# A two-layer convolution on eight cores: own buffers for three chunks of the last pair, a ring of four for the shifted copy, and another place for the last statistics products

## The chip, the cores and the metric

The kernel runs on the 8 cores of one Trainium2 chip; each core takes 8 of the 64 images and no core waits for another. The time is device microseconds of the slowest core. The kernel before took 239.2 us in the median of three runs (238.41 to 240.93).

## What is computed

Two layers, each of which adds to its input a convolution of the normalised input. Layer 0's convolution takes each channel from a place that is shifted by a few rows and columns of its own (up to 3, many channels by nothing) and mixes the channels by a 64x64 matrix; layer 1's is a plain 64x64 mix of channels.

```python
x_padded = jnp.pad(x, ((0, 0), (0, 0), (P, P), (P, P)))
sampled = x_padded[:, c_idx[:, None, None], h_idx[:, :, None], w_idx[:, None, :]]
out = jnp.einsum('bchw,co->bohw', sampled, weight) + bias[None, :, None, None]
...
x = x + _L0_conv_ref(_gn(x), L0_conv_weight, L0_conv_bias, L0_conv_offsets)
x = x + _L1_conv_ref(_gn(x), L1_conv_weights)
```

`_gn` is a group norm: mean and variance over groups of two channels and the whole 112x112 plane of an image. x is 64x64x112x112 float32, so each layer's weights for an image depend on a pass over all of that image.

## The kernel before

**Tiling.** Two images make a pair: 128 partitions (64 channels x 2) and 12544 columns. A core has four pairs. A pair is cut into 7 chunks of 1792 columns (896 KB, the unit of loads, gathers and most stores), 14 groups of 896 columns (two PSUM banks, the unit of an evacuation) and 28 pieces of 448 (one matmul). There are three buffers for pairs, `pairs0` to `pairs2`, so pair 3 is loaded into `pairs0`, chunk by chunk, as pair 0's chunks are stored. Both layers write their results over the pair in its buffer.

**The shifted copy.** Layer 0 needs each channel from a shifted place. POOL issues, for every chunk, an indirect DMA that reads the shifted channels from HBM into `shifted0` to `shifted6` (L395). It reads the input again; channels with no shift are skipped. VectorE then overwrites the edges, where the shift runs out of the plane, with the channel's mean (`edge`, L645 and L649).

**Matmuls.** TensorE runs four 64x64 tiles at a time. Two take the plain part of layer 0 (L795, L796, weights `w_plain` with the identity in them), two the shifted part of the group before (L750, L751) or half of a layer 1 group (L770, L771). A "duo" is two groups of layer 1, one for each half of the array. Pair n's layer 1 duos are spread over the loop of pair n + 1 and later by the table `DUOS_AFTER`; the last nine duos (two of pair 2, `leftover`, and the seven of pair 3, `last`) stand at the end.

**PSUM.** Layer 0's groups use `slot0` and `slot1` (pair 0 has all four slots), layer 1's `l1_slot0` and `l1_slot1`. The small products of the statistics ("stats" and "mean" of each chain) take a turn in the two layer 1 slots, in the list `turns`; who takes a slot waits for whoever had it two turns before (`wait_turn`).

**Chains.** Layer 0's weights of pair n come from VectorE's `bn_stats` over all 28 pieces (L554), then a chain of small steps between VectorE, TensorE and ScalarE (`x_group_stats`, `x_variance`, `x_root`, `x_weights`, `x_mean_product`, `x_bias`). Layer 1's come from sums that the layer 0 evacuations leave behind and from squares that ScalarE adds up (L411); its chain is `x1_...` with the same names.

**Who evacuates.** Layer 0's groups are evacuated by VectorE (L656), some by ScalarE (L429, table `GROUPS_BY_SCALAR`); layer 1's by ScalarE (L422), in part by VectorE (L662). Each engine's queue is in order. The order is written out by hand in the loops over n and g of each engine; `STATS_AFTER` says after which group of pair n VectorE takes how many pieces of pair n + 1's statistics.

**Queues of transfers.** SP issues all loads and stores in order: pair 0's loads; pair 1's, once the first gather of pair 0 has landed; pair 2's, once the last gather of pair 0 has landed. Then, for pair 3, store and load alternate: the load of chunk j stands two stores behind the store of chunk j and waits until that has landed (`stored`). Then come the other stores. POOL's gathers of pair n wait for chunk 4 (pair 1: chunk 5) of that pair's loads, and gather j waits until the matmuls of chunk j of pair n - 1 have read `shifted` j.

## Time and profile before

| | |
|---|---|
| median of three runs | 239.2 us (238.41 to 240.93) |
| the profiled execution | 242.07 us, slowest core's span 240.3 us |
| spans of the cores | 233.3 to 240.3 us |
| TensorE matmul busy | 165.2 us, 69% |
| VectorE busy | 161.7 us, 67% |
| ScalarE busy | 111.7 us, 46% |
| DMA | 69.15 MB in 13267 packets, mean 288 GB/s |
| loads and stores (SP's queue), gathers (POOL's queue) | 51.63 MB, 17.27 MB |

Busy times overlap, since a core's engines work side by side; what counts is who waits for whom. The span goes from the first to the last instruction of a core. A row of the timeline gives the start in us, the duration in us, engine, line, operation, output and input, and in square brackets how long the engine had stood idle before it and what ended that. For a DMA the row is its issue; when it lands is told by what waits for it, or by a line "DMA to landing".

### The profile page before, as it was taken

To read this page: it belongs to the slowest core of one execution; us is meant where nothing else is said; L and a number is where in the kernel's file an instruction comes from. 1 tells how busy PE (TensorE), PEld (TensorE's weight loads), DVE (VectorE), ACT (ScalarE), POOL (GpSimd) and SP (SyncE) were. 2 spreads that over 40 slices of the span, in tenths; PEclk is the share of its full clock that TensorE was granted. 3 is DMA by queue.
4 is the path that set the end of the run, shared out by engine and by line. 5 is a ranking of instruction groups with operands and counts; after the bars stand their busy time and mean duration, and the time that the engine had idled before them with its cause. 6 is when DMAs were issued, how large, how long until landed. Compare 5 with 4: busy or idle time off the path is not lost. (4 is left out here: it accounts for less than half of the span.)

```text
span 240.3 us, 3968 instructions; the slowest of 8 cores (233.3 to 240.3 us)
## 1 busy us (share of the span) xinstructions
PE 165.2 (69%) x1516; PEld 83.0 (35%) x1516; DVE 161.7 (67%) x398; ACT 111.7 (46%) x145; POOL 41.6 (17%) x49
## 2 busy tenths in 40 slices
PE   0130059997128998988899959667999999689200
PEld 0020025552014544433336423223656544236100
DVE  3998952799973488996567858944596887427300
ACT  2020002999400598876537673472145666546300
POOL 8931720000730031111100003511000000000000
PEclk9999999999555999999999988995899999799955
DMA  5999999999999999999999779999984549598996
GB/s 70 289 328 327 315 308 323 337 334 329 322 341 333 335 321 335 336 283 320 286 333 323 299 227 266 313 306 359 341 281 143 194 116 282 197 254 258 309 322 217
DMA packets 13267, 69.15 MB, mean 288 GB/s; under 512 B 3032, under 2 KB 3160, under 8 KB 13248
## 3 DMA queue, kind: packets, MB, share of 16 engines
q1 hardware_dynamic: 9056, 51.63, 67.2%
q0 software_dynamic: 4032, 17.27, 22.7%
q8 instruction: 12, 0.20, 0.3%
q14 instruction: 7, 0.06, 0.1%
q10 hardware_dynamic: 160, 0.00, 0.0%
HBM read 51.63 MB, written 25.69 MB: 322 GB/s over the span
## 5 line engine op out<-in xcount | busy, mean ns | idle before, releaser
L795 PE MATMUL slot<-pairs,w_plain 64*64 64x448 f32 x200 | 89.4, 577 | 6.9 <-DVE pairs L656 6.9
L796 PE MATMUL slot<-pairs,w_plain 64*64 64x448 f32 x200 | 89.5, 578 | 0.0
L750 PE MATMUL slot<-shifted,w_swapped 64*64 64x448 f32 x200 | 86.8, 560 | 1.7 <-remote 1.5
L751 PE MATMUL slot<-shifted,w_swapped 64*64 64x448 f32 x200 | 87.3, 563 | 0.0
L770 PE MATMUL l_slot<-pairs,w_scaled 64*64 64x448 f32 x200 | 78.9, 567 | 0.5 <-ACT pairs L422 0.5
L771 PE MATMUL l_slot<-pairs,w_scaled 64*64 64x448 f32 x200 | 78.8, 566 | 0.0
L656 DVE TENSOR_SCALAR_CACHE_REDUCE pairs<-slot,bias 128x896 f32<-128x896 f32 x39 | 44.7, 1147 | 30.8 <-PE slot L751 30.2
L554 DVE BATCH_NORM_STATS2 bn<-pairs 128x6 f32<-128x448 f32 x112 | 61.9, 614 | 4.1 <-DMA pairs<-in_x 4.0
L411 ACT ACTIVATE square_out<-pairs,shift_guess 128x1792 bf16<-128x1792 f32 (+1 forms) x32 | 51.2, 1599 | 22.7 <-DVE pairs L656 21.7
L395 POOL DMA_INDIRECT shifted<-in_x,index x28 | 27.9, 995 | 120.9 <-DMA pairs<-in_x 58.6
L422 ACT ACTIVATE pairs<-l_slot,bias 128x896 f32<-128x896 f32 x39 | 37.7, 993 | 20.6 <-PE l_slot L771 20.6
L795 PEld LDWEIGHTS slot<-pairs,w_plain 64*64 64x64 f32 x200 | 25.2, 140 | 37.8 <-DVE pairs L656 20.4
L770 PEld LDWEIGHTS l_slot<-pairs,w_scaled 64*64 64x64 f32 x200 | 25.5, 140 | 17.3 <-issue 9.7
L750 PEld LDWEIGHTS slot<-shifted,w_swapped 64*64 64x64 f32 x200 | 23.8, 137 | 19.7 <-issue 14.2
L796 PEld LDWEIGHTS slot<-pairs,w_plain 64*64 64x64 f32 x200 | 25.2, 140 | 0.0
L771 PEld LDWEIGHTS l_slot<-pairs,w_scaled 64*64 64x64 f32 x200 | 25.2, 140 | 0.0
L751 PEld LDWEIGHTS slot<-shifted,w_swapped 64*64 64x64 f32 x200 | 23.9, 136 | 0.0
L429 ACT ACTIVATE pairs<-slot,bias 128x896 f32<-128x896 f32 x11 | 11.1, 1005 | 16.3 <-PE slot L751 12.8
L662 DVE TENSOR_SCALAR pairs<-l_slot,bias 128x896 f32<-128x896 f32 x11 | 12.6, 1150 | 4.4 <-PE l_slot L771 4.4
L827 PE MATMUL l_slot<-moments,group_mean 64*64 64x3 f32 x16 | 1.3, 228 | 16.9 <-DVE moments L559 16.0
L439 ACT ACTIVATE x_small<-x_small 128x2 f32<-128x2 f32 x4 | 0.8, 204 | 22.8 <-DVE x_small L580 22.8
L382 POOL MEMSET shifted<- 128x1792 f32 x7 | 11.0, 1627 | 0.0
(112 smaller groups left out, 172.5 us busy)
## 6 DMA issues: line engine op xcount, KB each, us to landing
pairs<-in_x SPq DMA_DIRECT2D x28, 896.0 KB, 18.5
out<-pairs SPq DMA_DIRECT2D x28, 448.0 KB, 6.7
out<-pairs SPq DMA_DIRECT2D x12, 896.0 KB, 7.5
out<-pairs SPq DMA_DIRECT2D x8, 224.0 KB, 3.6
shifted<-in_x,index POOLq DMA_INDIRECT x28, 20.2
params<-in_parameters SPq DMA_DIRECT2D x2, 119.5 KB, 3.2
offs<-in_offsets ACTq DMA_DIRECT2D x2, 0.5 KB, 2.5
```

What stands on the lines that cost most here:

```text
L395: nc.gpsimd.indirect_dma_start(shifted[j][:], None, x_elements, bass.IndirectOffsetOnAxis(ap=index[:, n, j:j + 1], axis=0), bounds_check=S ...
L411: nc.scalar.activation(square_out[:, 0:(end - first) * GROUP], pair(n)[:, first * GROUP:end * GROUP], ACT.Square, bias=shift_guess[:, n % ...
L422: nc.scalar.activation(pieces_of(pair(n), g), l1_slot_of(t), ACT.Identity, bias=bias1[:, n % 2, side:side + 1]).then_inc(l1_evacuated, 1)
L554: return V.bn_stats(bn[:, k, :], pair(n)[:, k * PIECE:(k + 1) * PIECE])
L656: V.tensor_scalar(pieces_of(pair(n), g), slot_of(t), bias0[:, n % 2, :], None, ALU.add, ALU.add, accum_out=x1_sums[:, n % 2, 0, g:g + 1]). ...
L662: V.tensor_scalar(pieces_of(pair(n), g), l1_slot_of(t), bias1[:, n % 2, 1:2], None, ALU.add).then_inc(l1_added, 1)
L750: nc.tensor.matmul(into[HIGH, :], weight[LOW, :], piece[LOW, :], start=False, stop=True)
L751: ins = nc.tensor.matmul(into[LOW, :], weight[HIGH, :], piece[HIGH, :], start=False, stop=True)
L770: nc.tensor.matmul(into[to_low, :], weight[LOW, :], piece[LOW, :], start=True, stop=True)
L771: ins = nc.tensor.matmul(into[to_high, :], weight[HIGH, :], piece[HIGH, :], start=True, stop=True)
L795: nc.tensor.matmul(into[LOW, :], weight[LOW, :], piece[LOW, :], start=True, stop=False)
L796: ins = nc.tensor.matmul(into[HIGH, :], weight[HIGH, :], piece[HIGH, :], start=True, stop=False)
```

## The change

Three things change.

1. Pair 3's chunks 0 to 2 get buffers of their own (`spare0` to `spare2`), in all that reads or writes them (`columns_of`). Their loads follow pair 2's loads on SP with no wait. Pair 0's stores of chunks 3 to 6 now stand ahead of those of chunks 0 to 2, and the loads of pair 3's chunks 3 to 6 come between them.
2. The space comes from the shifted copy: four buffers in a ring instead of seven. The gather of chunk j of pair n uses buffer (7n + j) mod 4 and waits for the matmuls of the chunk four before it. VectorE mends the edges one chunk ahead instead of two.
3. The "stats" and "mean" products of the last chain (layer 1 of pair 3) leave the list `turns` and lie in layer 0's `slot0` and `slot1`; the first products of layer 1 that use those slots then wait for the chain's bias too.

```diff
-        shifted = [sb(f"shifted{j}", [P, CHUNK]) for j in range(CHUNKS)]
+        shifted = [sb(f"shifted{j}", [P, CHUNK]) for j in range(SHIFTED)]
+        spare = [sb(f"spare{j}", [P, CHUNK]) for j in range(SPARE)]
...
+        def has_spare(n, j):
+            return n >= PAIR_BUFS and j < SPARE
+
+        def columns_of(n, first, end):
+
+            j = first // CHUNK
+            if has_spare(n, j):
+                return spare[j][:, first - j * CHUNK:end - j * CHUNK]
+            return pair(n)[:, first:end]
...
+        def shifted_chunk(n, j):
+            return shifted[(n * CHUNKS + j) % SHIFTED]
...
         for d in leftover:
             turns += [("group", t) for t in duo_groups(d)]
-            if d == leftover[0]:
-                turns.append(("stats", x1_chain(PAIRS - 1)))
-        turns.append(("mean", x1_chain(PAIRS - 1)))
+
...
         def wait_turn(engine, turn):
 
+            if turn not in turns:
+                wait_l0_out(engine, TOTAL - 1)
+                return
...
         def stats_bank(kind, number):
+            if (kind, number) not in turns:
+                return slots[("stats", "mean").index(kind)][:, 0, :]
             return turn_slot((kind, number))[:, 0, :]
...
-                if n >= PAIR_BUFS:
+                if n >= PAIR_BUFS and not has_spare(n, j):
...
-            for n in range(PAIR_BUFS, PAIRS):
-                for j in range(CHUNKS + STORES_AHEAD):
-                    if j < CHUNKS:
-                        store(n - PAIR_BUFS, j)
-                    if j >= STORES_AHEAD:
-                        load(n, j - STORES_AHEAD)
-            for n in range(PAIRS - PAIR_BUFS, PAIRS):
+
+            for j in range(SPARE):
+                load(PAIRS - 1, j)
+            for j in range(SPARE, CHUNKS + STORES_AHEAD):
+                if j < CHUNKS:
+                    store(0, j)
+                if j >= SPARE + STORES_AHEAD:
+                    load(PAIRS - 1, j - STORES_AHEAD)
+            for j in range(SPARE):
+                store(0, j)
+            for n in range(1, PAIRS):
...
-            for j in range(CHUNKS):
+            for j in range(SHIFTED):
                 nc.gpsimd.memset(shifted[j][:], 0.0).then_inc(shifted_cleared, 1)
...
-                    if n > 0:
-                        pool.wait_ge(l0_filled, (n - 1) * GROUPS + (j + 1) * CHUNK_GROUPS)
+                    if n * CHUNKS + j >= SHIFTED:
+
+                        pool.wait_ge(l0_filled, (n * CHUNKS + j - SHIFTED + 1) * CHUNK_GROUPS)
...
-                    if g % CHUNK_GROUPS == 0 and 2 <= g // CHUNK_GROUPS + 2 < CHUNKS:
-                        edge(n, g // CHUNK_GROUPS + 2)
+                    if g % CHUNK_GROUPS == 0 and g // CHUNK_GROUPS + 1 < CHUNKS:
+                        edge(n, g // CHUNK_GROUPS + 1)
...
                         wait_l0_out(pe, TOTAL - 1)
+                        pe.wait_ge(bias_ready, x1_chain(PAIRS - 1) + 1)
```

On POOL, the gathers of pair 0 and the first of pair 1, before; what stands in brackets is what the instruction waits for (`l0_filled` counts groups whose layer 0 matmuls are done):

```order
L395 DMA shifted3<-in_x,index 128x1792
L395 DMA shifted4<-in_x,index 128x1792
L395 DMA shifted5<-in_x,index 128x1792
L395 DMA shifted6<-in_x,index 128x1792
L395 DMA shifted0<-in_x,index 128x1792 [waits l0_filled,x_loaded1_5,index_ready]
L395 DMA shifted1<-in_x,index 128x1792 [waits l0_filled]
```

and now:

```order
L422 DMA shifted3<-in_x,index 128x1792
L422 DMA shifted0<-in_x,index 128x1792 [waits l0_filled]
L422 DMA shifted1<-in_x,index 128x1792 [waits l0_filled]
L422 DMA shifted2<-in_x,index 128x1792 [waits l0_filled]
L422 DMA shifted3<-in_x,index 128x1792 [waits l0_filled,x_loaded1_5,index_ready]
L422 DMA shifted0<-in_x,index 128x1792 [waits l0_filled]
```

The gathers of pair 0's chunks 4 to 6 had no wait; now each waits for matmuls of the same pair.

On VectorE, in the loop of pair 0 from its group 4 to its group 8, before (L656 evacuates a group of layer 0; L649 mends a chunk; BN_STATS are statistics of pair 1):

```order
L656 TENSOR_SCALAR pairs0,x1_sums<-slot0,bias0 128x896 [waits l0_filled]
L649 COPY_PREDICATED shifted4<-col_mask,x_stats 128x16x2x3 [waits gathered4]
L656 TENSOR_SCALAR pairs0,x1_sums<-l1_slot0,bias0 128x896 [waits l0_filled]
L649 COPY_PREDICATED shifted5<-col_mask,x_stats 128x16x2x3 [waits gathered5]
L554 BN_STATS bn<-pairs1 128x6 [waits x_loaded1_1]
L554 BN_STATS bn<-pairs1 128x6 x3
L656 TENSOR_SCALAR pairs0,x1_sums<-slot0,bias0 128x896 [waits l0_filled]
```

and now:

```order
L683 TENSOR_SCALAR pairs0,x1_sums<-slot0,bias0 128x896 [waits l0_filled]
L676 COPY_PREDICATED shifted3<-col_mask,x_stats 128x16x2x3 [waits gathered3]
L683 TENSOR_SCALAR pairs0,x1_sums<-l1_slot0,bias0 128x896 [waits l0_filled]
L676 COPY_PREDICATED shifted0<-col_mask,x_stats 128x16x2x3 [waits gathered4]
L581 BN_STATS bn<-pairs1 128x6 [waits x_loaded1_1]
L581 BN_STATS bn<-pairs1 128x6 x3
L683 TENSOR_SCALAR pairs0,x1_sums<-slot0,bias0 128x896 [waits l0_filled]
```

The mending of each chunk has moved one even group later. On SP, what follows pair 2's loads now, up to the last load:

```order
L353 DMA spare2<-in_x 128x1792
L362 DMA out<-pairs0 64x1792 [waits l1_evacuated]
L363 DMA out<-pairs0 64x1792
L360 DMA out<-pairs0 128x1792 [waits l1_evacuated]
L362 DMA out<-pairs0 64x1792 [waits l1_evacuated]
L363 DMA out<-pairs0 64x1792
L353 DMA pairs0<-in_x 128x1792 [waits stored0_3]
L360 DMA out<-pairs0 128x896 [waits l1_evacuated]
L362 DMA out<-pairs0 64x896
L363 DMA out<-pairs0 64x896
L353 DMA pairs0<-in_x 128x1792 [waits stored0_4]
```

Before, the first three stores of pair 0 and the loads behind them stood ahead of these.

## Rows read from the trace of the kernel before

**Rows 1.** The page: the span; DMA share by slice; a row of the issues.

```profile
span 240.3 us, 3968 instructions; the slowest of 8 cores (233.3 to 240.3 us)
...
DMA  5999999999999999999999779999984549598996
...
pairs<-in_x SPq DMA_DIRECT2D x28, 896.0 KB, 18.5
```

**Rows 2.** The spans of the cores, with the mean granted clock.

```profile
core 6: 236.3 us, clock 0.922
```

**Rows 3.** A stretch: busy of PE, PEld, DVE, ACT, POOL; granted clock, DMA share, GB/s.

```profile
140.00:150.00 10.00, 7.38 (x58) 2.58 (x50) 7.33 (x15) 4.64 (x7) 1.97 (x2) 0.83 0.89 259
```

**Rows 4.** Timelines of ScalarE (first row) and VectorE in pair 0's loop.

```profile
40.55 1.01 ACT L429 ACTIVATE pairs<-slot,bias 128x896 f32<-128x896 f32 x1 [8.61 <-PE slot L751]
...
49.14 0.30 DVE L649 COPY_PREDICATED shifted<-col_mask,x_stats 128x96 f32<-128x96 int32 x1
...
52.89 0.54 DVE L645 COPY_PREDICATED shifted<-row_mask,x_stats 128x336 f32<-128x336 int32 x1 [0.32 <-DMA shifted<-in_x,index]
...
55.76 1.14 DVE L656 TENSOR_SCALAR_CACHE_REDUCE pairs<-l_slot,bias 128x896 f32<-128x896 f32 x1
...
60.00 3.26 DVE L554 BATCH_NORM_STATS2 bn<-pairs 128x6 f32<-128x448 f32 x6
```

**Rows 5.** Timelines of VectorE and TensorE in pair 2's loop.

```profile
141.66 0.63 DVE L554 BATCH_NORM_STATS2 bn<-pairs 128x6 f32<-128x448 f32 x1 [2.62 <-DMA pairs<-in_x]
143.41 1.00 PE L795 MATMUL slot<-pairs,w_plain 64*64 64x448 f32 x1 [2.55 <-DVE pairs L656]
```

**Rows 6.** Timelines of TensorE and (second row) ScalarE in the tail.

```profile
206.96 0.28 PE L842 MATMUL l_slot<-x_totals,group_share 64*64 64x2 f32 x4 [1.87 <-ACT pairs L422]
211.06 1.90 ACT L422 ACTIVATE pairs<-l_slot,bias 128x896 f32<-128x896 f32 x2 [2.34 <-PE l_slot L771]
212.22 0.28 PE L874 MATMUL l_slot<-x_stats,w_scaled 64*64 64x1 f32 x4 [0.68 <-ACT pairs L422]
213.11 0.56 PE L770 MATMUL l_slot<-pairs,w_scaled 64*64 64x448 f32 x1 [0.28 <-ACT pairs L422]
```

**Rows 7.** VectorE's waits for loads, 116 to 160 us: cores 4, 1, 0.

```profile
DVE bn L554 <- DMA pairs<-in_x: 3.1, 2, 2.6
DVE bn L554 <- DMA pairs<-in_x: 3.6, 2, 2.4
DVE bn L554 <- DMA pairs<-in_x: 0.3, 1, 0.3
```

**Rows 8.** Timeline of SP's queue: pair 1's loads, pair 0's stores.

```profile
29.76 4.23 SPq L332 DMA_DIRECT2D pairs<-in_x  x7
...
99.46 0.47 SPq L340 DMA_DIRECT2D out<-pairs  x1
...
109.81 0.60 SPq L341 DMA_DIRECT2D out<-pairs  x1
```

**Rows 9.** Timeline of POOL: gathers of pairs 0, 1 and 2.

```profile
22.68 1.18 POOL L395 DMA_INDIRECT shifted<-in_x,index  x1 [8.32 <-issue]
...
26.76 0.99 POOL L395 DMA_INDIRECT shifted<-in_x,index  x1 [0.30 <-issue]
...
30.64 0.99 POOL L395 DMA_INDIRECT shifted<-in_x,index  x1 [0.30 <-issue]
...
61.06 0.99 POOL L395 DMA_INDIRECT shifted<-in_x,index  x1 [0.30 <-issue]
...
84.67 0.99 POOL L395 DMA_INDIRECT shifted<-in_x,index  x1 [16.15 <-PE slot L751]
```

**Rows 10.** The gather issued at 26.76 alone: its line of landing.

```profile
DMA to landing us min/median/max: 11.3/11.3/11.3
```

**Rows 11.** Timeline of VectorE around pair 1: mending chunk 1, after group 6.

```profile
75.33 0.30 DVE L649 COPY_PREDICATED shifted<-col_mask,x_stats 128x96 f32<-128x96 int32 x1 [1.30 <-DMA shifted<-in_x,index]
...
96.05 0.30 DVE L649 COPY_PREDICATED shifted<-col_mask,x_stats 128x96 f32<-128x96 int32 x1
```

48 lines of the change are left out of this document (25 added, 23 removed).

## The prediction

> **What bounds the kernel now.** First the page: the span is 240.3 us, and the digits of the DMA engines read 9 from the second slice to the 23rd, then fall to 7, and from 180 us to 4 or 5 [rows 1]. So for three quarters of the time the DMA engines are full, and any transfer that is asked for comes late. Then the spans of the cores: core 4, the one profiled, ends at 240.3 us [rows 1], the next, core 6, at 236.3 [rows 2]; core 4 has trouble that the others don't. The stretches of ten microseconds show where: from 140 us the DMA share is 0.89, and the granted clock 0.83 of the full 2.4 GHz [rows 3].
>
> I call layer 0 of pair n, with what lies beside it, "stage n": stage 0 ends at about 60 us, stage 1 at 116, stage 2 at 164. In each, VectorE takes the group out of PSUM, mends the edges of a shifted chunk, and computes statistics of the next pair, all in one queue. In stage 0 it is what bounds: from 49 us on it goes from the mending of one chunk to the next, with one wait of 0.32 us, for the gather of chunk 6, and its last statistics follow at 60.00 without a gap [rows 4]. The weights of pair 1 hang on those statistics.
>
> In stage 2 of core 4, VectorE waits for loads of pair 3, 2.62 us at the longest. TensorE then stands 2.55 us behind it and starts again with matmuls of 1.00 us where a warm one takes 0.56 [rows 5, 6]. Core 4 waited 3.1 us for loads in this stage, core 1 3.6, core 0 0.3 [rows 7]: this stall is in some cores only. The tail has its own chain [rows 6].
>
> **What the change does, and its cost.**
>
> (a) Loads of pair 3. Chunks 0 to 2 follow pair 2's loads at once, and chunks 3 to 6 stand ahead of the stores of chunks 0 to 2. The load of chunk 3 then waits for one store, not for four and their queue. The store of chunk 3 goes out at about 99.5 us at the latest and its load behind that of chunk 5, at about 110 [rows 8]; even at the 18.5 us that the page gives a load [rows 1] it is there at 129, and VectorE asks for it at 139 (141.66 less 2.62 [rows 5]). So the waits of core 4 go: 3.1 us of VectorE, and of the slow clock 0.17 x 10 = 1.7 us. That is 4.8 us on core 4, and 0.3 on a core such as 0. What the next slowest core is then bounded by does not change: core 6 stays at 236.3. From the runs' median, whose slowest core I can't see, I take 2.0 us off (between 0.3 and 4.8). What is made late is the stores of chunks 0 to 2 of pair 0: nothing waits for them but the stores behind them, and from 180 us on the engines have room [rows 1].
>
> (b) The ring of four. Here a gather may only start when the matmuls of the chunk four before it are done. Before, all seven gathers of pair 0 were issued from 22.68 to 30.64 us [rows 9]. Now chunks 4, 5 and 6 wait for chunks 0, 1 and 2 of the same pair, and stage 0 takes one every 3 to 4 us. The group that ends chunk 0 is filled when ScalarE takes it, at 40.55 [rows 4], so gather 4 is issued near 40.8. How long does one gather take that has nothing ahead in its own queue? No row shows it for this stretch, so I bound it. Below: the first of pair 0, issued at 22.68, released SP's next load at 29.76: 7.1 us, with one load left in the other queue. Above: the second of pair 1, issued at 61.06, landed when VectorE's wait ended at 75.33: 14.3 us, behind another gather [rows 8, 9, 11]. Gathers in a row under full queues land (52.9 - 38.1) / 3 = 4.9 us apart, where 38.1 is 26.76 + 11.3 and 52.9 ends a wait of VectorE [rows 4, 9, 10]. So the first of pair 1 landed at 70.4; issues are 1.3 us apart (22.68 to 30.64 in six steps), so it was issued at 59.8 and took 10.6 us. It met a full load queue. At 40.8 the seven loads of pair 1, queued from 29.76 [rows 8], are in the way too; I take 10.6.
>
> Gather 4 lands at 51.4. VectorE now needs it after group 6, at 49.14 [rows 4] (the new order mends one chunk ahead, not two): 2.3 us late. Then 0.2 of mending, 2.2 of statistics, 1.1 of evacuation: at 54.9 it wants chunk 5, which lands 4.9 after chunk 4, at 56.3: 1.4 us late. After 3.5 us more, at 59.8, it wants chunk 6, due at 61.2 at the latest. In the old order the same place was reached at 56.9 (55.76 and 1.14 [rows 4]). So the stage ends 2.9 to 4.3 us later; I take 3.5. With the lower bound (7.1 us) it is 0.3, with the upper (14.3) about 7. The cover that fails is the old early issue. Behind VectorE's mending stand the evacuations and the statistics, and behind those TensorE and the start of pair 1: all moves by the full amount. Pair 2's loads wait for gather 6 and go later too, but pair 1's loads fill the engines until about 60.
>
> The Trainium skill (DMA: Bandwidth & Descriptors, section "Anatomy of one DMA — SWDGE (gpsimd) path") fits such a DMA as 2.0 us plus bytes / 436e3. By that a gather of 917 KB takes an estimated 4.1 us and the cost here is nothing; the rows above show more than that at every gather, so I go by the rows. A gather that quick is rival 1.
>
> (c) Stages 1 to 3 with the ring. The end of chunk 0 of pair 1, which now releases gather 4 of pair 1, released the first gather of pair 2 before, issued at 84.67 [rows 9]. Chunk 4 is wanted after group 6, at 96.05 [rows 11]. That is 11.4 us against 10.6: just in time, with 0.8 us to spare. Chunks there take 4.9 us, as long as a gather, so chunks 5 and 6 follow in step. I put it at 0. Stages 2 and 3 have the same lead and emptier queues: 0.
>
> (d) POOL clears four chunks instead of seven before the diagonals: hidden under pair 0's loads, 0.
>
> (e) The last chain. The statistics' products of pair 3 go to layer 0's slots and needn't wait for ScalarE to free one: 1.87 us on TensorE at 206.96. But the next steps meet other waits: the root on ScalarE stands behind two evacuations, and the second group of the next duo needs the second of these slots, so that duo still ends near 211. The mean's product then goes 0.7 us earlier than at 212.22, and the first product of the last seven duos waits for the evacuation that starts at 211.06 and not for the bias: it may start at 212.0 instead of 213.11, its partner at about 213.0 [rows 6]. Gain between 0.1 and 1.8 us; I take 0.8. The last stores wait for these groups and follow.
>
> **Sum.** On the profile: core 4 240.3 + 3.5 - 4.8 - 0.8 = 238.2, core 6 236.3 + 3.5 - 0.8 = 239.0, which is then the slowest. The execution took 242.07 us, 1.8 above its longest span, so 240.8. But it lies 2.9 us above the median of 239.2, on which a forecast must stand: 239.2 + 3.5 - 2.0 - 0.8 = 239.9 us.
>
> **Rivals.**
> 1. *A lone gather is quick.* For it: 7.1 us at pair 0's first. Against: a full load queue at 40 us. Then (b) costs 0.3: 239.2 + 0.3 - 2.0 - 0.8 = 236.7, and 234 if the slowest core is one like core 4. This side is faster.
> 2. *The ring is late in stage 1 too.* It decides once a lone gather takes more than 11.4 us. For it: the gathers of that stage share the engines with ten queued loads instead of seven, and the pair's second took 14.3. At 13 us it is 1.6 us late there, and stage 0 loses 2.4 more than I sum: 239.9 + 4.0 = 243.9. This is slower.
> 3. *The loads of pair 3 do not get early enough.* SP runs its queue in order, and the load of chunk 4 stands behind the stores of chunk 6, which wait for the last group of stage 1. If store and load take over 18 us each as now, chunk 6 comes at 155 as before, (a) gives nothing, and it is 239.9 + 2.0 = 241.9. Against: three stores fewer ahead of them. It would be inside the range.
>
> **How the numbers follow.** Forecast (the lateness in stage 0 eats what (a) and (e) give) 0.43; rival 1 0.25; rival 2 0.24; rival 3 0.08. About 1% is what a measurement can tell: 236.8 to 241.6 is "no change". Faster: 0.19 of rival 1 and 0.06 of the forecast, where its slowest core is like core 4: 0.25. Slower: rival 2's 0.24, and 0.06 where the others run high: 0.30. The rest is 0.45. The range goes from rival 1's middle, 235.0, to a little above rival 2's 243.9, 244.5. The forecast's own range is 237.5 to 242.
>
> **What would show it.** VectorE's rows of stage 0: a wait of 2 to 3 us for a gather at chunk 4, about 1 at chunks 5 and 6; its first evacuation of pair 1 some 3.5 us later. POOL: gather 4 issued near 41 us. Stage 2: no wait for loads in any core. TensorE: statistics' products at the tail within 0.5 us of the last square. If the gathers land in 7 us, (b) is wrong and the time falls; if edges wait in stage 1, rival 2 is on.

## The result and the profile after

The changed kernel takes 244.77 us (median of 10 runs, 241.98 to 246.19), the kernel before 240.16 us on the same chip (median of 10 runs). The ratio is 1.016, with a 95% interval from 1.011 to 1.021: the change makes the kernel 1.6% slower. (A ratio is taken over the undisturbed runs alone, so it can rest on fewer of them than the median; the profiled executions of the kernel before and of e11 were disturbed ones.) Set on the 239.2 us from which the forecast started, that is 243.1 us. The forecast was 239.9, no change: it is 3.2 us too low. Set so, the measured time lies inside the stated range (235.0 to 244.5) and outside the forecast's own (237.5 to 242).

The profiled execution took 244.96 us. Its page, to be read against [rows 1]:

```profile
span 243.2 us, 3965 instructions; the slowest of 8 cores (234.8 to 243.2 us)
...
DMA  5999999998999999878999999999798858599995
...
pairs<-in_x SPq DMA_DIRECT2D x25, 896.0 KB, 16.2
...
spare<-in_x SPq DMA_DIRECT2D x3, 896.0 KB, 29.6
```

The DMA engines are still full almost everywhere, but there is a new dip in slices 17 to 19, from 97 to 115 us. Three loads of pair 3 now stand ahead of the first stores. The spans of the cores, to be read against [rows 2]:

```profile
core 4: 237.7 us, clock 0.938
...
core 6: 243.2 us, clock 0.924
```

Core 4, slowest before, is 2.6 us better. Core 6 is 6.9 us worse. So a comparison of two slowest cores would mix two things, and I use the mean over the eight cores instead. The mark for the end of a stage is VectorE's writing of `w0_swapped`, the weights of the next pair. Here are the second such row of the timeline of core 6, first of the kernel before, then of the kernel after:

```profile
73.15 0.25 DVE L593 TENSOR_SCALAR w_swapped<-w_moved,x_small 128x64 f32<-128x64 f32 x1
```

```profile
79.12 0.25 DVE L620 TENSOR_SCALAR w_swapped<-w_moved,x_small 128x64 f32<-128x64 f32 x1
```

The table is worked out from such rows: for each core the end of each of the four writings, the end of the last writing of `w1_scaled` (the weights of the last chain), and the last instruction, then the mean over eight cores. "Stage 3" runs from the fourth writing of `w0_swapped` to the last of `w1_scaled`, the tail from there to the end. One profiled execution of each kernel stands in it. The standard deviation over the cores is 0.1 to 0.6 us in stages 0 and 1 (1.0 in stage 0 of e11), 0.4 to 1.9 in stage 2, and 0.4 to 1.7 behind it.

| Kernel | start | stage 0 | stage 1 | stage 2 | stage 3 | tail | end |
|---|---|---|---|---|---|---|---|
| before | 33.1 | 39.8 | 41.7 | 45.3 | 45.3 | 30.5 | 235.6 |
| after | 33.3 | 44.9 | 42.2 | 45.2 | 43.5 | 29.6 | 238.7 |
| e1, last chain alone | 33.9 | 39.7 | 41.8 | 46.3 | 44.0 | 29.7 | 235.5 |
| e3, ring of four alone | 33.8 | 45.2 | 42.2 | 46.4 | 44.7 | 29.6 | 241.9 |
| e4, pair 0 borrows buffers | 33.8 | 41.2 | 42.0 | 44.2 | 43.8 | 30.0 | 235.1 |
| e6, late stores | 33.3 | 44.9 | 42.0 | 44.0 | 44.8 | 30.6 | 239.7 |
| e8, old last chain | 33.4 | 45.0 | 42.1 | 45.2 | 44.4 | 29.3 | 239.5 |
| e9, order of mending alone | 33.5 | 40.8 | 42.1 | 45.0 | 45.1 | 29.8 | 236.3 |
| e10, e4 and old mending in pair 0 | 34.0 | 39.7 | 42.4 | 44.6 | 43.8 | 29.8 | 234.3 |
| e11, the same with a ring of five | 33.6 | 39.9 | 42.5 | 43.6 | 43.2 | 29.9 | 232.6 |
| e12, the same with a ring of six | 33.1 | 39.9 | 42.4 | 43.8 | 43.5 | 29.8 | 232.6 |

The first two lines say where the 3.1 us went: 5.1 us lost in stage 0 and 0.5 in stage 1, nothing gained in stage 2, 1.8 gained in stage 3 and 0.9 in the tail, and 0.2 lost at the start.

Two of these differences need care. The tail's 0.9 us are not the new last chain's: e3, e8 and e9 keep the old one and have tails of 29.3 to 29.8 us too. Most likely it is this one execution of the kernel before that is long there. The ratio of the runs agrees, as by it the loss is 3.9 us (0.016 x 240.16) and not 3.1. And stage 3 goes by the granted clock. It takes 42.6 to 42.8 us in the four cores of the kernel after that had 1.00 all through it, and 44.2 to 44.3 in the other four, which had 0.96. No core of the kernel before had 1.00: 44.9 to 46.4 us at 0.90 to 0.99. With the old last chain (e8) the three cores with 1.00 take 43.4 to 43.6. So at equal clock the new chain is worth 0.8 us. The other 1.0 of the 1.8 goes mostly with the clock; cores 2 and 3 of the kernel before, at 0.99 and 0.98, also waited 3.6 and 5.1 us for gathers there.

**Stage 0.** The timeline of VectorE in core 6, against [rows 4]:

```profile
52.86 0.30 DVE L676 COPY_PREDICATED shifted<-col_mask,x_stats 128x96 f32<-128x96 int32 x1 [2.05 <-DMA shifted<-in_x,index]
...
58.05 0.30 DVE L676 COPY_PREDICATED shifted<-col_mask,x_stats 128x96 f32<-128x96 int32 x1 [1.75 <-DMA shifted<-in_x,index]
...
61.86 0.53 DVE L672 COPY_PREDICATED shifted<-row_mask,x_stats 128x336 f32<-128x336 int32 x1
...
69.83 0.18 DVE L633 TENSOR_REDUCE x_totals<-x_sums 128x2 f32<-128x28 f32 x1 [0.63 <-ACT square_out L438]
```

VectorE stands 2.05 us before it can mend chunk 4 and 1.75 us before chunk 5; chunk 6 is there in time. Then, at the end of the stage, it waits 0.63 us for ScalarE, which runs late too. GpSimd's timeline has the cause, against [rows 9]:

```profile
42.16 0.99 POOL L422 DMA_INDIRECT shifted<-in_x,index  x1 [14.70 <-PE slot L776]
45.38 0.99 POOL L422 DMA_INDIRECT shifted<-in_x,index  x1 [2.24 <-PE l_slot L776]
48.58 0.99 POOL L422 DMA_INDIRECT shifted<-in_x,index  x1 [2.21 <-PE slot L776]
```

Gather 4 leaves at 42.16 and lets VectorE go on at 52.86: 10.7 us. VectorE was ready for it at 52.86 - 2.05 = 50.81. The ring gives a lead of 8.65 us to a transfer that takes 10.7. Over the eight cores these waits add up to 2.8 to 4.0 us, 3.5 in the mean.

**Stage 2.** No core waits for a load any more; before, cores 1, 3 and 4 did, for over 3 us each. But VectorE now stands here (core 6), behind a gather that GpSimd issued at 136.05:

```profile
152.17 0.29 DVE L676 COPY_PREDICATED shifted<-col_mask,x_stats 128x96 f32<-128x96 int32 x1 [3.51 <-DMA shifted<-in_x,index]
```

```profile
136.05 0.99 POOL L422 DMA_INDIRECT shifted<-in_x,index  x1 [3.65 <-PE slot L776]
```

That gather took 16.1 us (152.17 - 136.05), and VectorE was ready for it 12.6 us after its issue (152.17 - 3.51 - 136.05). Just ahead of it, at 133 to 136 us, SyncE has issued the deferred stores of pair 0's chunks 0 to 2. Two rows of its timeline:

```profile
133.89 0.47 SPq L362 DMA_DIRECT2D out<-pairs  x1
134.42 0.64 SPq L363 DMA_DIRECT2D out<-pairs  x1
```

Waits for gathers in this stage are 3.5, 2.4, 2.4, 1.8, 1.5 and 0.7 us in six cores and none in two, 1.5 in the mean. The waits for loads in the kernel before were 1.3 in the mean. One has taken the place of the other.

**The tail.** Timelines of TensorE and ScalarE in core 6, against [rows 6]:

```profile
208.84 0.28 PE L868 MATMUL slot<-x_totals,group_share 64*64 64x2 f32 x4 [1.10 <-DVE x_totals L633]
...
212.62 0.56 PE L796 MATMUL l_slot<-spare,w_scaled 64*64 64x448 f32 x1
```

```profile
211.47 1.91 ACT L449 ACTIVATE pairs<-l_slot,bias 128x896 f32<-128x896 f32 x2 [0.85 <-PE l_slot L797]
```

The statistics' product no longer waits 1.87 us for ScalarE but 1.10 us for the totals themselves, and from it to the first product of the last seven duos it is 3.8 us now, 6.15 before. That product follows the evacuation that ScalarE starts at 211.47, as forecast.

### The profile page after: what moved, and what is told of

The parts are those of the page before. It is cut to its first block, busy times and chain, and to the rows that moved or that the text cites. A ratio compares the mean times of both kernels' runs of the same rounds, so it can differ in the third digit from the quotient of the medians.

```text
span 243.2 us, 3965 instructions; the slowest of 8 cores (234.8 to 243.2 us)
## 1 busy us (share of the span) xinstructions
PE 165.2 (68%) x1516; PEld 78.9 (32%) x1516; DVE 159.6 (66%) x398; ACT 112.1 (46%) x145; POOL 36.9 (15%) x46
## 3 DMA queue, kind: packets, MB, share of 16 engines
q0 software_dynamic: 4032, 17.27, 22.8%
## 4 chain that ended last, share of the span: by engine, by line
PE 46%; DMA 20%; DVE 18%; ACT 3%; issue 3%; SPq 2%; ACTq 0%; POOLq 0%; DVEq 0%
PE slot L821 14%; DMA shifted<-in_x,index 12%; PE slot L775 11%; PE l_slot L796 10%; DMA pairs<-in_x 8%; DVE bn L581 7%; DVE pairs L683 5%; PE l_slot L775 2%; ACT square_out L438 2%; PE slot L796 2%; SPq L353 2%; DVE moments L585 2%; PE l_slot L885 1%; PE l_slot L797 1%; PE slot L822 1%
## 5 line engine op out<-in xcount | busy, mean ns | idle before, releaser
L775 PE MATMUL slot<-shifted,w_swapped 64*64 64x448 f32 x200 | 85.5, 553 | 3.6 <-DVE shifted L676 3.4
L776 PE MATMUL slot<-shifted,w_swapped 64*64 64x448 f32 x200 | 85.9, 555 | 0.0
L821 PE MATMUL slot<-pairs,w_plain 64*64 64x448 f32 x176 | 80.3, 585 | 5.4 <-DVE pairs L683 5.4
L822 PE MATMUL slot<-pairs,w_plain 64*64 64x448 f32 x176 | 80.5, 587 | 0.0
L796 PE MATMUL l_slot<-pairs,w_scaled 64*64 64x448 f32 x188 | 76.8, 550 | 0.1
L797 PE MATMUL l_slot<-pairs,w_scaled 64*64 64x448 f32 x188 | 76.9, 550 | 0.0
L581 DVE BATCH_NORM_STATS2 bn<-pairs 128x6 f32<-128x448 f32 x100 | 55.1, 612 | 2.5 <-DMA pairs<-in_x 2.3
L683 DVE TENSOR_SCALAR_CACHE_REDUCE pairs<-slot,bias 128x896 f32<-128x896 f32 x33 | 37.8, 1147 | 27.0 <-PE slot L776 24.0
L438 ACT ACTIVATE square_out<-pairs,shift_guess 128x1792 bf16<-128x1792 f32 (+1 forms) x29 | 45.8, 1580 | 18.4 <-DVE pairs L683 17.3
L449 ACT ACTIVATE pairs<-l_slot,bias 128x896 f32<-128x896 f32 x37 | 35.7, 994 | 12.8 <-PE l_slot L797 12.8
L821 PEld LDWEIGHTS slot<-pairs,w_plain 64*64 64x64 f32 x176 | 22.4, 142 | 32.7 <-DVE pairs L683 17.2
L796 PEld LDWEIGHTS l_slot<-pairs,w_scaled 64*64 64x64 f32 x188 | 23.5, 136 | 16.6 <-issue 9.2
L797 PEld LDWEIGHTS l_slot<-pairs,w_scaled 64*64 64x64 f32 x188 | 23.5, 136 | 0.0
L822 PEld LDWEIGHTS slot<-pairs,w_plain 64*64 64x64 f32 x176 | 22.4, 142 | 0.0
L676 DVE COPY_PREDICATED shifted<-col_mask,x_stats 128x96 f32<-128x96 int32 x28 | 8.3, 295 | 7.7 <-DMA shifted<-in_x,index 7.3
## 6 DMA issues: line engine op xcount, KB each, us to landing
spare<-in_x SPq DMA_DIRECT2D x3, 896.0 KB, 29.6
```

Of the source, the lines that this page charges most:

```text
L438: nc.scalar.activation(square_out[:, 0:(end - first) * GROUP], columns_of(n, first * GROUP, end * GROUP), ACT.Square, bias=shift_guess[:, ...
L449: nc.scalar.activation(group_of(n, g), l1_slot_of(t), ACT.Identity, bias=bias1[:, n % 2, side:side + 1]).then_inc(l1_evacuated, 1)
L581: return V.bn_stats(bn[:, k, :], columns_of(n, k * PIECE, (k + 1) * PIECE))
L683: V.tensor_scalar(group_of(n, g), slot_of(t), bias0[:, n % 2, :], None, ALU.add, ALU.add, accum_out=x1_sums[:, n % 2, 0, g:g + 1]).then_in ...
L775: nc.tensor.matmul(into[HIGH, :], weight[LOW, :], piece[LOW, :], start=False, stop=True)
L776: ins = nc.tensor.matmul(into[LOW, :], weight[HIGH, :], piece[HIGH, :], start=False, stop=True)
```

## The experiments

The theory behind them: the loss lies in stage 0, where gathers 4 to 6 of pair 0 can only be issued when chunks 0 to 2 have been used. The rivals: the loss comes from the new order of loads and stores, or the gathers are slow by nature, or something else in the change costs the time.

**e1: the last chain alone, in the kernel before.**

```diff
-            if d == leftover[0]:
-                turns.append(("stats", x1_chain(PAIRS - 1)))
-        turns.append(("mean", x1_chain(PAIRS - 1)))
...
+            if (kind, number) not in turns:
+                return slots[("stats", "mean").index(kind)][:, 0, :]
```

> The kernel before with the third part alone: the last chain's products lie in layer 0's slots. Theory: this part gains about 2 us (ratio 0.990 to 0.994), since in the changed kernel TensorE went from the last square to the first product of the last seven duos in 4.0 us where it took 7.2, and did so with a warm clock. Rival: the last stores are bound by their transfers, and an earlier chain gains under 0.5 us (ratio 0.998 to 1.002).

Measured: 240.88 us against 241.25, ratio 0.9973 (0.994 to 1.0006), about 0.65 us. It lies between the two expectations, near the 0.8 that the prediction took, but the interval reaches "no gain". Stage 3 is 1.3 us and the tail 0.8 us shorter than before in the table. Stage 2 is 1.0 longer in this execution, which nothing in the edit touches; I take it for the noise of this stage, whose standard deviation over the cores is 1.7 us.

**e2: pair 0's gathers issued as late as the ring issues them, seven buffers kept, and pair 0 mended one chunk ahead.**

```diff
+                    elif j >= 4:
+                        pool.wait_ge(l0_filled, (j - 3) * CHUNK_GROUPS)
```

> The kernel before, with all its seven shifted buffers and its order of loads and stores; only the gathers of pair 0's chunks 4 to 6 wait, as in the ring, for the matmuls of chunks 0 to 2, and pair 0's edges are mended one chunk ahead. Theory: the whole loss is here, 4 to 5 us (ratio 1.017 to 1.021), with waits of VectorE for gathers 4 and 5 of about 2 us each. Rival, the loss comes from the new order of loads and stores and from later stages: this kernel takes as long as before (0.998 to 1.003), because a lone gather is taken up again by pair 1's loads.

Measured: 250.76 us (median of 6, 244.49 to 252.77); the times scatter too much for a ratio. The loss is there and is larger than that of the ring itself (e3). In stage 0, 46.7 us long in the mean, VectorE waits 3.2 to 4.5 us for gathers, as in the kernel after. But in cores 4 to 7 one more wait, of 1.7 to 2.3 us, stands at the last evacuation, as here in the timeline of core 4, with a releaser that the trace calls remote (TensorE in core 7):

```profile
67.51 1.15 DVE L658 TENSOR_SCALAR_CACHE_REDUCE pairs<-slot,bias 128x896 f32<-128x896 f32 x1 [1.91 <-remote]
```

Core 5 has 2.28 us there. The group was late, and why is not settled. So e2 shows that late gathers and the later mending, in pair 0 alone, are enough to lose several microseconds. It doesn't part the two, and its size is no measure.

**e3: the ring of four alone, for all pairs, with the mending order that goes with it; SyncE's order and the last chain of the kernel before.**

```diff
-        shifted = [sb(f"shifted{j}", [P, CHUNK]) for j in range(CHUNKS)]
+        shifted = [sb(f"shifted{j}", [P, CHUNK]) for j in range(SHIFTED)]
...
+                    if n * CHUNKS + j >= SHIFTED:
+                        pool.wait_ge(l0_filled, (n * CHUNKS + j - SHIFTED + 1) * CHUNK_GROUPS)
```

> The kernel before with the ring of four for all pairs and the mending one chunk ahead, but no buffers of pair 3's own, the old order of stores and loads, and the old tail. Theory: 5 to 6 us over before (ratio 1.021 to 1.027): the loss of stage 0 and up to 1 us of gathers that come late in stage 2. If the order of loads and stores were the cause of the gathers' lateness in stage 2, VectorE waits for none there, and some cores wait for loads of pair 3, as before.

Measured: 245.94 us, ratio 1.0216 (1.0176 to 1.0255). The ring with its mending order loses 2.2%, no less than the whole change (1.6%; the intervals overlap). Stage 0 is 45.2 us, as after. Stage 2 is told by the waits of VectorE in core 1:

```profile
DVE bn L558 <- DMA pairs<-in_x: 5.5, 1, 5.5
...
DVE shifted L653 <- DMA shifted<-in_x,index: 0.3, 1, 0.3
```

With the old order of loads and stores all eight cores wait for loads there (2.2 us in the mean), and none for a gather by more than 0.3. So the waits for gathers in stage 2 of the kernel after come from the new order of SyncE's queue together with the ring, not from the ring alone.

**e4: the kernel after, but pair 0's chunks 4 to 6 are gathered into the three spare buffers, which stand empty until pair 3's loads.** The ring then starts with pair 1, and each of pair 3's early loads waits until its buffer has been used.

```diff
-            return shifted[(n * CHUNKS + j) % SHIFTED]
+            if n == 0:
+                return (shifted + spare)[j]
+            return shifted[((n - 1) * CHUNKS + j) % SHIFTED]
```

> The changed kernel, but pair 0's chunks 4 to 6 are gathered into the three buffers that pair 3's first chunks will need only later, so all seven gathers of pair 0 are issued at once again and the ring begins with pair 1. Theory: the 5 us of stage 0 come back: 4 to 5 us under the changed kernel, about 239.5 (ratio to before 0.990 to 1.000), and VectorE waits for no gather over 0.5 us before pair 1. Rival, the lateness only moves on because the engines are full: under 2 us are gained on the changed kernel (ratio to before over 1.008).

Measured: 240.5 us, ratio 0.9958 (0.9921 to 0.9995). The waits for gathers in stage 0 are gone in every core, and stage 0 falls from 45.2 (e3) or 44.9 (after) to 41.2 us. So late gathers in pair 0 cost 4.0 us or a little less. Two things are left over. Stage 0 is still 1.4 us longer than before. And in stage 2 core 3 still waits 3.8 us for gathers, four others 0.3 to 1.2. TensorE's weight loads show the first, in core 5, from 37 to 64 us:

```profile
PEld slot L780 <- DVE spare L681: 2.2, 2, 1.5
PEld l_slot L780 <- DVE shifted L681: 1.1, 2, 0.8
PEld l_slot L780 <- DVE spare L681: 0.9, 1, 0.9
```

They wait for VectorE's mending (L681). In the kernel before no such wait stands in that stretch. This became e9.

**e5: the kernel after, with pair 1's loads 2 to 6 held back until gathers 4, 5 and 6 of pair 0 have landed, two loads for each of the first two and one for the last.**

```diff
+                    if n == 1 and j in (2, 4, 6):
+                        sp.wait_ge(gathered[j // 2 + 3], 16)
```

> The kernel after the change, but pair 1's loads no longer stand in the DMA queues in front of pair 0's late gathers: loads 2 and 3 wait until gather 4 of pair 0 has landed, 4 and 5 until gather 5, 6 until gather 6. Nothing of the computation is changed. It asks why the gather issued at 42.2 us lands 10.7 us later in the kernel after. Theory: a lone gather is short, and most of the 10.7 us is the full queue ahead of it (its first packet starts 4.7 us after the issue in a run with the same timing, and its packets then take 4.9 us beside the loads). Gathers 4 to 6 then land within 4 to 6 us of their issue, VectorE's two waits for them in stage 0 (2.1 and 1.8 us in core 6) shrink below 0.5 us each, and the end of stage 0 (second writing of w0_swapped) comes from 78.2 us to about 75. Pair 1's chunks come late instead, so the whole time may not gain; it is not what this run is for. Rival: the 10 us belong to the gather itself, issued alone by GpSimd. Then gathers 4 to 6 land 9 to 11 us after their issue as before and the waits stay at 1.5 to 2 us.

The line of landing of gather 4 in core 0, in the kernel after:

```profile
DMA to landing us min/median/max: 10.3/10.3/10.3
```

and in e5, with VectorE's mending of chunks 4 and 6 in the same core:

```profile
DMA to landing us min/median/max: 4.8/4.8/4.8
```

```profile
51.43 0.29 DVE L678 COPY_PREDICATED shifted<-col_mask,x_stats 128x96 f32<-128x96 int32 x1
...
61.73 0.53 DVE L674 COPY_PREDICATED shifted<-row_mask,x_stats 128x336 f32<-128x336 int32 x1 [3.52 <-DMA shifted<-in_x,index]
```

Gather 4 lands 4.8 us after its issue and no longer 10.3, gather 5 5.1 and no longer 12.1. Over the eight cores the trace's packets say the same: the first packet of gather 4 starts 4.6 us after the issue in the kernel after and 1.5 us here (medians). So over half of the 10 us are the loads in front of the gather, then beside it; without them it takes about 5 us. By the fit in the Trainium skill (DMA: Bandwidth & Descriptors, section "Anatomy of one DMA — SWDGE (gpsimd) path"), 2.0 us plus bytes / 436e3, a gather of a whole chunk of 917 KB takes an estimated 4.1 us. The trace comes near it here, with 4.8 us, and not in the kernel after, with 10.3. But unshifted channels are skipped: the 28 gathers moved 17.27 MB, 617 KB each in the mean. For that size the same fit of the Trainium skill gives an estimated 3.4 us, so 4.8 is 1.4 us above it.

The wait for chunk 4 is gone, but gather 6 meets the loads that were let go meanwhile, and its 3.52 us of wait are as much as the two in this core in the kernel after (1.69 and 1.59). Stage 0 doesn't come down to 75 us as expected (its end is 80.1, with 46.9 us the longest here), and the time is 245.56 us (2 runs; ratio 1.024, 1.016 to 1.032). The statement on the latency held; the one on stage 0 didn't, since the held loads only moved the queue to the next gather.

**e6: the kernel after, with the deferred stores of pair 0's chunks 0 to 2 behind pair 1's.**

```diff
-            for j in range(SPARE):
-                store(0, j)
             for n in range(1, PAIRS):
                 for j in range(CHUNKS):
+                    if n == 2 and j == 0:
+                        for i in range(SPARE):
+                            store(0, i)
```

> The kernel after the change, with one thing moved: SyncE issues the deferred stores of pair 0's chunks 0 to 2 behind those of pair 1 (at the start of pair 2's stores) and no longer at 133 to 136 us. It asks what makes VectorE wait for gathers in stage 2, where before it waited for loads. Theory: the stores of pair 0 issued at 133 to 135 us stand in the queues ahead of pair 2's gathers issued at 136 and 141 us (16 us to land). Without them these gathers land in 10 to 12 us, VectorE's waits for gathers in stage 2 (3.5, 2.4, 2.4, 1.8 us in cores 6, 0, 3, 2) fall below 0.5 us, and the time comes down by 1.5 to 2.5 us, to about 242.5. Rival: the gathers are late because the ring releases their buffers late and the queues are full anyway (loads of pair 3, stores of pair 1): the waits stay within 1 us of what they were and the time within 0.5 us.

Core 6's wait for gathers in stage 2 falls from 3.5 us to this row:

```profile
DVE shifted L677 <- DMA shifted<-in_x,index: 1.1, 2, 0.8
```

Over the cores it falls from 1.5 to 0.35 us in the mean (three cores keep 0.6 to 1.1, where under 0.5 was expected), and stage 2 from 45.2 to 44.0 us. In core 0 the gathers of pair 2's chunks 5 and 6 took 15.0 and 16.0 us in the kernel after and take 9.4 and 7.0 here. But the time does not fall: 246.27 us, ratio 1.0205 (1.0129 to 1.0281). Stage 3 is 1.3 us and the tail 1.0 us longer in the table. VectorE's waits for gathers are back in stage 3, 0.85 us in the mean and 2.7 in core 4, where the kernel after has none. That the moved stores cause them fits and was not tested. So the cause of the waits in stage 2 was named rightly, and the gain in time did not come.

**e7: e4 and e6 together.** (The edits are the two above.)

> Both repairs at once: pair 0's shifted chunks 4 to 6 are gathered into the three spare buffers (as in the run that lent them), and the stores of pair 0's chunks 0 to 2 go behind pair 1's. If the two losses are the two named, late gathers in stage 0 and a store burst ahead of the gathers in stage 2, this one has both gains of the new order and none of its costs: 238 to 239 us against 241 for before, ratio 0.985 to 0.995, with under 0.5 us of waits for gathers and for loads in stages 0 and 2. If the store burst costs nothing, it stays at the ratio of the run that lent the buffers alone, 0.996.

Measured: 240.47 us, ratio 0.9954 (0.9904 to 1.0004), the same as e4. Stage 2 is 43.9 us and no core waits more than 1.2 us for gathers, but nothing is left of it at the end. This and e6 agree: moving those stores is worth nothing that the runs can tell.

**e8: the kernel after with the last chain of before.**

```diff
+            if d == leftover[0]:
+                turns.append(("stats", x1_chain(PAIRS - 1)))
+        turns.append(("mean", x1_chain(PAIRS - 1)))
```

> The kernel after the change without its third part: the last chain's products wait as before for the slots of layer 1. In the kernel before, the third part alone gave 0.65 us. In the kernel after, the last square of TensorE and its next product lie 4.0 us apart instead of 7.2, and its clock is granted in full there. Theory: the part is worth about 1 us to 1.5 us in the kernel after, so this one is 1 us or more slower than the kernel after: 246 us. Rival: it is worth nothing beyond noise there, since the last groups wait for ScalarE's evictions anyway: 244.8 us.

TensorE in core 6:

```profile
209.94 0.28 PE L869 MATMUL l_slot<-x_totals,group_share 64*64 64x2 f32 x4 [1.87 <-ACT pairs L451]
...
215.97 0.56 PE L797 MATMUL l_slot<-spare,w_scaled 64*64 64x448 f32 x1 [0.28 <-ACT pairs L451]
```

The 1.87 us for ScalarE are back, and the way to the last duos is 6.0 us again instead of 3.8. Measured: 245.31 us, ratio 1.022 (1.016 to 1.028), against 1.016 (1.011 to 1.021) for the kernel after. The intervals overlap, so the runs alone don't part the two; the end is 0.8 us later in the table, and stage 3 is 0.9 longer (0.8 at equal clock, as said under the table). So it is about 0.8 us, a little under the 1 to 1.5 expected.

**e9: the order of mending alone, in the kernel before.**

```diff
-            edge(0, 1)
...
-                        edge(n, g // CHUNK_GROUPS + 2)
+                        edge(n, g // CHUNK_GROUPS + 1)
...
-                    edge(n + 1, 1)
```

> The kernel before, with one part of the change alone that the prediction did not price: VectorE mends the edges of a shifted chunk one chunk ahead of its use and no longer two. All seven shifted buffers, the old order of SyncE and the old last chain stay. In the kernel after, the waits for gathers in stage 0 (2.8 to 3.8 us a core) do not account for all of the 5.0 us by which its end is later, and in the run that lent the spare buffers the waits for gathers in stage 0 are gone and its end is still 1.3 us later than before, with TensorE and its weight loads waiting 0.7 to 1.5 us, several times, for the mending. Theory: this order alone costs 1.0 to 1.5 us in stage 0 (its length 40.8 to 41.3 us against 39.8) and about as much in the whole, ratio 1.003 to 1.006; TensorE shows waits for the mending in stage 0. Rival: the lent buffers or something else cost it, and this kernel is the same as before, stage 0 at 39.8 +- 0.3.

TensorE's weight loads in core 0 wait for the mending (L649), and at 58.30 so does a product:

```profile
PEld slot L748 <- DVE shifted L649: 2.7, 3, 1.4
...
PEld l_slot L748 <- DVE shifted L649: 2.0, 3, 0.9
```

```profile
58.30 0.59 PE L748 MATMUL slot<-shifted,w_swapped 64*64 64x448 f32 x1 [0.67 <-DVE shifted L649]
```

Stage 0 is 40.8 us, 1.0 longer than before; stages 1 to 3 are within 0.4. The mean end is 0.6 later. The runs say 244.62 us, ratio 1.0115 (1.0054 to 1.0177), but that ratio, above the expected 1.003 to 1.006, rests on two of the six runs, and I take the stage for the size. There the theory held, at its lower edge. This run shows one thing more. In stages 1 to 3 VectorE waits for no transfer at all, where before it waited 0.9 us for gathers in stage 1, 1.3 for loads in stage 2 and 2.0 for gathers in stage 3 (means over the cores). The stages are 42.1, 45.0 and 45.1 us long all the same, against 41.7, 45.3 and 45.3. The mending order may itself cost part of what those waits did. But e1, which leaves that order alone, says the same of stage 1: waits for gathers of 2.5 us in the mean against 0.9 before, and lengths of 41.8 and 41.7. So a wait of VectorE is not always worth its length.

**e10: e4, with pair 0 mended two chunks ahead again.**

```diff
+            edge(0, 1)
...
+                    ahead = 2 if n == 0 else 1
+                    if g % CHUNK_GROUPS == 0 and g // CHUNK_GROUPS + ahead < CHUNKS:
+                        edge(n, g // CHUNK_GROUPS + ahead)
```

> The run that lent pair 0's chunks 4 to 6 the spare buffers, and in pair 0, where all seven chunks have a buffer, the mending goes two chunks ahead again. Theory (the order of mending costs 1.0 to 1.5 us in stage 0): the length of stage 0 comes back to 39.8 to 40.2 us from 41.1, and the time falls by about 1 us against the run that lent alone, ratio to before 0.990 to 0.993. Rival (it costs nothing): stage 0 stays at 41.1 and the ratio at 0.996.

Measured: 239.09 us against 242.04, ratio 0.9895 (0.9854 to 0.9935). Stage 0 is 39.7 us, as before the change. This version beats both kernels, and by more than the measurement is uncertain. What it has left is waits for gathers in stage 2, 1.4 us in the mean, 2.9 in core 5 and most in core 0, which is also its slowest, with a span of 239.3 us:

```profile
DVE shifted L681 <- DMA shifted<-in_x,index: 4.9, 2, 4.5
```

**e11: the same with a ring of five and two spare buffers.**

```diff
-SHIFTED, SPARE = 4, 3
+SHIFTED, SPARE = 5, 2
```

> The kernel above with the buffers split otherwise: a ring of five for the shifted copy and two spare buffers, so that only chunks 0 and 1 of pair 3 have buffers of their own. Theory: with one more buffer a gather may start a chunk (about 5 us) earlier, and the waits for gathers in stage 2 (up to 3.8 us in a core in the run that lent) go; chunk 2 of pair 3 is then loaded behind pair 0's store, late by nothing that VectorE notices. It would be 0.3 to 1 us faster than the kernel above, ratio 0.985 to 0.992. Rival: the third early load is needed, and waits for loads of pair 3 come back in stage 2 as in before (0.3 to 3.6 us): ratio 0.993 to 1.

Measured: 239.17 us against 242.04. The ratio given is 0.976 (0.969 to 0.984), but it rests on two of its six runs; from the medians over all runs it would be 0.988, like e10. That it is faster than e10 is therefore not shown by the times. Its trace is better: no core waits for a gather or a load in stage 2, and that stage is 43.6 us against 44.6, with a deviation between the cores of 0.5 us instead of 1.5. One core (5) has waits of 1.6 and 1.3 us for transfers in stage 0, which is why that stage's deviation is 1.0.

**e12: the same with a ring of six and one spare buffer.**

```diff
-SHIFTED, SPARE = 5, 2
+SHIFTED, SPARE = 6, 1
```

> The run with a ring of five, two spare buffers and the mending two ahead in pair 0, split once more: a ring of six and one spare buffer, so that only chunk 0 of pair 3 is loaded early and pair 0's chunk 6 borrows its buffer. It asks what the early loads are worth once no gather is late. With a ring of five there were no waits for gathers or loads from stage 0 to stage 2 in seven of eight cores. Theory (two early loads do what is needed, the third was idle): with one, chunks 1 and 2 of pair 3 wait for stores of pair 0 and waits for loads of 0.5 to 3 us come back in stage 2 of some cores; stage 2 grows from 43.4 to about 44 us and the time by 0.5 to 1.5 us against a ring of five, ratio to before 0.985 to 0.992. Rival (early loads are worth nothing, all comes from the order of the stores and the new last chain): the same as a ring of five, no waits for loads, median ratio near 0.98.

Measured: 237.23 us against 238.69, ratio 0.998 (0.994 to 1.002). The waits for loads that the theory wanted back did not come. These are all of VectorE's waits in core 4, the slowest, from 118 to 165 us:

```profile
DVE pairs L688 <- PE slot L783: 7.7, 7, 2.7
DVE bias L664 <- PE l_slot L912: 0.5, 1, 0.5
```

No core has one for a transfer there. So of the three early loads one is enough to keep those waits away. That the other buffers are worth more in the ring is what the traces suggest; the times don't show it. The table has e12 level with e11, the times have it level with the kernel before, while e10 is 1% below it and the intervals of the two just miss each other; which of e10 to e12 is the fastest stays open.

## Why the prediction missed

**Stage 0, term (b): the mechanism held, the size was short.** Gather 4 issued at 40.8 and landing 10.6 us later was the forecast; in core 6 it was issued at 42.16 and took 10.7 (cores 0 to 3: 10.3 to 10.9). The waits of VectorE add up to 3.5 us in the mean, the amount that was taken; in core 6 they are 2.05 and 1.75 us for chunks 4 and 5, where 2.3 and 1.4 were forecast, and none for chunk 6, where 1.4 more was. What they cost is a little more than their sum: from e3 or the kernel after to e4, stage 0 loses 3.7 to 4.0 us with them.

**The first step that failed is the mending order, which the prediction named and did not price.** "The new order mends one chunk ahead, not two" was used there only to find when VectorE needs chunk 4. That TensorE needs the mended chunk too, and had it early only because of the old order, was left out. It costs 1.0 us alone (e9), and 1.5 us come back when it is undone (41.2 in e4, 39.7 in e10). With 3.7 to 4.0 for the gathers that is 4.7 to 5.5 us; stage 0 lost 5.1, and 3.5 were forecast.

**Stage 1, part of term (c): nearly right.** Rival 2 said the ring would be late there too. Its waits did not come. Pair 1's gather 4 took 10.3 to 11.4 us in cores 0 to 3, against the 10.6 taken, and VectorE came for it 13.0 us after its issue, not 11.4. The stage is 0.5 us longer; 0.4 of that stand in e9 too, with the mending order alone.

**Stage 2, terms (a) and (c): the second step that failed, and the larger, 2.0 of the 3.2 us.** I took 2.0 us off for the earlier loads and put the ring at 0 because of "the same lead and emptier queues". The loads did come early enough: no core waits for one. But the gathers wait in that stage now, 1.5 us in the mean against 1.3 for the loads before, and the stage is as long as it was (45.2 and 45.3). The lead was not quite the same: VectorE comes for gather 4 of pair 2 at 12.3 us after its issue in core 1, which does not wait, against 13.0 in stage 1. And the queues were not emptier. The stretch from 140 to 150 us in core 6, first before, then after:

```profile
140.00:150.00 10.00, 8.56 (x88) 3.74 (x84) 9.61 (x20) 7.29 (x8) 4.11 (x5) 1.00 0.86 274
```

```profile
140.00:150.00 10.00, 9.81 (x102) 4.76 (x96) 7.87 (x15) 8.04 (x11) 1.97 (x2) 1.00 1.00 334
```

The DMA engines' share is 0.86 before and 1.00 now. The stores that I called harmless ("nothing waits for them but the stores behind them") stood in front of gathers. e6 takes them away and the waits go to 0.35 us. So (a) was worth 0 in place of 2.0. Part of that may be that the waits before were not worth their full length, as in e9; how much is open. Rival 3 had this amount, by another way: it wanted the loads late. The room that the prediction gave those stores "from 180 us on" was also read too widely: in the page's line the 9s end with slice 22, not 23, and only slices 31 to 33 and 35 show a 4 or 5. And the stores went out at 133 us, long before it.

The prediction also had only the waits for loads in view [rows 7]. In the kernel before, core 0, which has almost none of these, waits a little later (in stage 3 of the table) for a gather of pair 3:

```profile
163.34 0.30 DVE L649 COPY_PREDICATED shifted<-col_mask,x_stats 128x96 f32<-128x96 int32 x1 [3.58 <-DMA shifted<-in_x,index]
```

In stage 3 such waits add up to 2.0 us in the mean before, and to nothing after. So the change also took waits for gathers away, which no term had; by e9 little of that shows in the stage's mean length.

**The last chain, term (e): the size held.** 0.8 us was taken, e1 measures about 0.65, e8 against the kernel after gives 0.8 in the mean end, and stage 3 at a granted clock of 1.00 gives 0.8 as well. Each of the first two alone could be noise.

**Rival 1** fell for this kernel, as the rows had it: a gather took 10.7 us here. e5 shows on which condition it would have held: without loads in front, 4.8.

**The sum.** On the means it is 0.2 + 5.1 + 0.5 - 0.1 - 1.8 - 0.9 = 3.0 us (3.1 before rounding), where the forecast was +0.7. Stage 0 was short by 1.6, stage 2 by 2.0 and the start and stage 1 by 0.7. Stage 3 and the tail gave 2.7 where 0.8 was taken, and the 1.9 beyond it are mostly the clock of stage 3, which no term had, and a long tail in the profiled execution of the kernel before, which most likely is not the change's doing. So that the table misses the forecast by only 2.4 us is in part luck. Rival 2's 243.9 came closest to the measured 243.1, and that is luck too: its waits in stage 1 did not come.

## What to carry to other kernels

A ring's lead is what one reads between the release of a buffer and the need for its new contents; compare it with the latency under the traffic of that moment, stage by stage. Here a lead of 8.65 us against 10.7, and of 10.9 against 12.7 for the next chunk, cost a stage 4 us, and buffers that stood idle in just that stage gave it back. When an order in one engine's queue is changed, ask who reads its results, not only what it waits for. And when transfers are brought forward, look at which ones they or the ones they displace now stand in front of: a wait that is removed may come back for another transfer, so look at the waits for every kind of transfer, in every stage. And a wait of one engine is not yet a loss of time: compare the length of the stage, at the same granted clock, with and without it.

## What the runs showed of the hardware

The latency of an indirect gather more than doubles with loads in the other queue: 4.8 us without, 10.3 with them (core 0), and 16.1 us where stores were issued just ahead of it (core 6, stage 2). Moving those stores took the gathers of pair 2's chunks 5 and 6 in core 0 from 15.0 and 16.0 us to 9.4 and 7.0 (e6). Holding the loads doesn't remove that cost; they hit the next gather (12.4 us for gather 6 in core 0 of e5). A stretch at the lower clock shows in a stage's length: stage 3 took 42.6 us at a granted clock of 1.00 and 44.2 at 0.96 with the same program (cores 0 and 2 of the kernel after). And full engines in one place don't mean full engines all along. The same stretch of ten microseconds in core 6, with the columns of [rows 3], first before, then after:

```profile
100.00:110.00 10.00, 9.04 (x90) 3.63 (x82) 9.57 (x20) 7.65 (x10) 1.87 (x2) 1.00 1.01 301
```

```profile
100.00:110.00 10.00, 9.19 (x94) 4.25 (x88) 9.52 (x20) 7.91 (x10) 1.43 (x3) 1.00 0.75 207
```

The loads brought forward left a quarter of the DMA engines' time free here, and 30 us later the deferred stores met the gathers.
